# Edge softmax on 100 lanes of 1000 edges, carried values added by a mask product, the sum's logarithm spread

**Profiler page.** How to read it: one execution, slowest core, us unless ns; L and a number is a source line. 1 busy time by engine, 2 the same in 40 slices (tenths; PEclk the granted TensorE clock), 3 DMA queues, 4 the chain that set the end, 5 groups by cost and what they waited for, 6 DMA issues and landing times. The chain is left out here.

```text
span 3214.8 us, 47064 instructions
## 1 busy us (share of the span) xinstructions
PE 2135.3 (66%) x11572; PEld 1650.4 (51%) x11572; DVE 2097.2 (65%) x5561; ACT 1382.2 (43%) x3837; POOL 1905.4 (59%) x1547
## 2 busy tenths in 40 slices
PE   0665656653999963877777199997554443389883
PEld 0564655542666643867776066665422222366662
DVE  4665665647999965222222799996666776499891
ACT  0322322222666620434343066664055556377671
POOL 6677777711677632855661067764088885057777
PEclk9666666666999988767666599998866666588897
DMA  3676666721444468999997144444888886999971
GB/s 93 171 198 174 187 189 172 201 87 54 138 126 137 137 149 199 268 264 279 277 284 219 25 126 135 128 137 120 208 183 189 199 195 156 211 226 225 219 164 23
DMA packets 197476, 552.23 MB, mean 172 GB/s; under 512 B 109677, under 2 KB 117070, under 8 KB 178188
## 3 DMA queue, kind: packets, MB, share of 16 engines
q1 hardware_dynamic: 105638, 487.36, 56.4%
q0 software_dynamic: 89600, 62.77, 9.8%
q10 hardware_dynamic: 2150, 1.09, 0.1%
HBM read 344.39 MB, written 211.20 MB: 173 GB/s over the span
## 5 line engine op out<-in xcount | busy, mean ns | idle before, releaser
L797 POOL DMA_INDIRECT out_rows<-aggr_out_row,aggr_index x400 | 506.3, 1266 | 253.3 <-issue 162.3
L458 POOL DMA_INDIRECT first_pairs<-in_x,first_index x400 | 485.6, 1214 | 134.9 <-issue 116.1
L891 ACT ACTIVATE aggr_prod<-aggr_dst_v,aggr_alpha_c 125x96 f32<-125x96 f32 x1600 | 414.7, 342 | 291.0 <-PE aggr_dst_v L924 287.4
L1420 POOL DMA_INDIRECT out<-edges_final,edges_index x200 | 280.8, 1404 | 183.2 <-issue 171.2
L921 PE MATMUL aggr_src_v<-all_w_heads,aggr_xT 125*125 125x384 f32 x800 | 337.6, 504 | 18.8 <-DMA aggr_xT<-pairT 17.1
L1216 POOL DMA_INDIRECT nodes_src_row<-out_rows,nodes_index x200 | 300.1, 1500 | 73.8 <-issue 55.6
L1087 POOL DMA_INDIRECT second_row_edge<-out_rows,second_index x200 | 285.0, 1425 | 73.7 <-issue 55.7
L924 PE MATMUL aggr_dst_v<-all_w_heads,aggr_xT 125*125 125x384 f32 x800 | 326.1, 490 | 0.0
L1227 PE MATMUL nodes_dense<-nodes_resT,all_w_bar 96*96 96x500 f32 x200 | 141.8, 881 | 202.3 <-DMA nodes_resT<-x1T 202.3
L1139 DVE TENSOR_TENSOR second_resT_node<-second_resT_node,second_actT_node 96x2500 f32<-96x2500 f32 x20 | 55.3, 2764 | 305.6 <-ACT second_actT_node L1116 287.0
L853 DVE TENSOR_TENSOR aggr_prod<-aggr_src_v,aggr_alpha_c 125x384 f32<-125x384 f32 x400 | 222.2, 556 | 45.7 <-PE aggr_src_v L921 22.1
(11 more groups left out here) (229 smaller groups left out, 5520.7 us busy)
## 6 DMA issues: line engine op xcount, KB each, us to landing
aggr_xT<-pairT SPq DMA_DIRECT2D x40, 937.5 KB
norm_row<-out_rows SPq DMA_DIRECT2D x40, 840.0 KB
aggr_dst_row<-in_dst SPq DMA_DIRECT2D x40, 610.4 KB
h0T<-first_normT_node SPq DMA_DIRECT2D x20, 937.5 KB, 8.9
pairT<-first_normT_edge SPq DMA_DIRECT2D x20, 937.5 KB, 13.0
second_resT_node<-h0T SPq DMA_DIRECT2D x20, 937.5 KB
second_resT_edge<-pairT SPq DMA_DIRECT2D x20, 937.5 KB
x1T<-second_resT_node SPq DMA_DIRECT2D x20, 937.5 KB
```

The costliest lines, as they stand in the source:

```text
L458: pool.indirect_dma_start(pairs[b][:, j, :], None, A["x"], bass.IndirectOffsetOnAxis(index[b][:, j:j + 1], 0)).then_inc(gathered[b], 16)
L797: pool.indirect_dma_start(K.out[l][:, :], bass.IndirectOffsetOnAxis(index[b][:, j:j + 1], 0), out_row[b][:, j, :], None, bounds_check=N - ...
L891: last = nc.scalar.activation(prod[q][:, H + h, :], dst_v[s][0:P, h * D:(h + 1) * D], ACT.Copy, scale=alpha[b][:, H + h, j:j + 1])
L1420: pool.indirect_dma_start(K.y[:, :], bass.IndirectOffsetOnAxis(index[p][:, j:j + 1], 0), final[p][:, j, :], None, bounds_check=N - 1, oob_ ...
```

**Starting point.**

| what | before |
|---|---|
| time, three runs | 3223.2 us median (3207.22 to 3238.85) |
| profiled execution, time | 3216.53 us |
| profiled execution, span | 3214.8 us |
| VectorE busy | 2097.2 us (65%) |
| TensorE busy | 2135.3 us (66%) |
| bytes moved | 552.23 MB, mean 172 GB/s |

**Computes.**

```python
def _gat_layer(x, src, dst, W, a_src, a_dst, b):
    h = (x @ W).reshape(N, H, D)
    alpha_src = jnp.einsum('nhd,hd->nh', h, a_src)
    alpha_dst = jnp.einsum('nhd,hd->nh', h, a_dst)
    e = jax.nn.leaky_relu(alpha_src[src] + alpha_dst[dst], NEG_SLOPE)
    m = jax.ops.segment_max(e, dst, num_segments=N)
    p = jnp.exp(e - m[dst])
    denom = jax.ops.segment_sum(p, dst, num_segments=N)
    alpha = p / (denom[dst] + 1e-16)
    msg = h[src] * alpha[:, :, None]
    out = jax.ops.segment_sum(msg, dst, num_segments=N)
    return out.mean(axis=1) + b
# the message layer, on the output of the two attention layers
m = h[src] + edge_attr
aggr = jax.ops.segment_sum(m, dst, num_segments=N_NODES)
hidden = jax.nn.relu(aggr @ W1 + b1)
out = (1.0 + eps[0]) * h + hidden @ W2 + b2
```

**Modification.** The lanes become 100 of 1000 edges (4 heads by 25 blocks). After the link between lanes, the carried value is added to the first scan by one instruction with a mask, which is 1 as far as the lane's first segment reaches and is made once in the first stage. Layer 0 no longer spreads the destination logits from the segments' tails. The logarithm of the segment sum is spread and taken off the shifted logits, and a second exponential gives the weights; addition of TINY, reciprocal and the two products go. The lane of the destination logits is turned first, and VectorE starts when its inputs are there. Half of the copies back are VectorE's. During each softmax stage, ten chunks of `edge_attr` are copied from DRAM to DRAM into the layout in which the last stage reads them, and the stage waits for them; the last stage then reads pieces of 3840 bytes.

```diff
-LANES = H * CHUNKS
+BLOCKS = 25
+LANES, LANE_E = H * BLOCKS, E // BLOCKS
+LANE_T = LANE_E // P
...
+        back = slice(None, None, -1)
+        go.step(nc.vector.tensor_tensor_scan(K.within_f[:, :], K.cont_f[:, :], K.cont_f[:, :], 1.0, ALU.mult, ALU.mult))
+        nc.vector.tensor_tensor_scan(K.within_b[:, back], K.cont_b[:, back], K.cont_b[:, back], 1.0,
+                                     ALU.mult, ALU.mult).then_inc(self.flags_ready, 1)
+        go.step(nc.vector.tensor_scalar(K.within_p[:, :], K.within_f[:, :], BIG, -BIG, ALU.mult, ALU.add))
...
         sb, bank, sem = st.sb, st.bank, st.sem
-        LE = (LANES, EDGES_C)
+        LE = (LANES, LANE_E)
...
+        attr = K.attr.rearrange("(c j p) f -> c p j f", c=CHUNKS, p=P)
+        laid = K.attr_rows.rearrange("c p (j f) -> c p j f", j=ET)
...
+        ORDER = (1, 0, 2)
+        HALF = LANE_T // 2
+        SPREADS = 2 if l == 0 else 3
+        CHAIN = [scan, top, scan, total, scan][3 - SPREADS:]
+        FORWARD = [False, True, False, True, False][3 - SPREADS:]
+        LINKS = [links_b, links_m, links_b, links_f, links_b][3 - SPREADS:]
+        @block.sync
+        def _(sp):
+            half = CHUNKS // LAYERS
+            for c in range(l * half, (l + 1) * half):
+                dma_rows(sp, laid[c], attr[c], attr_laid)
+            sp.wait_ge(attr_laid, 32 * half)
...
             n = 0
-            for k in range(3):
-                j = 0
-                for cnt in FOUR:
+            for k in ORDER:
+                for half in range(2):
                     wait(pe, turn_used, n - 1)
-                    for q in range(cnt):
+                    for q in range(HALF):
...
-            for s in range(SCANS):
-                forward = s in (1, 3)
+            for s, (out, forward, links) in enumerate(zip(CHAIN, FORWARD, LINKS)):
                 pe.wait_ge(ends_ready, s + 1)
-                at = EDGES_C - 1 if forward else 0
-                nc.tensor.transpose(link_row[0:1, 0:LANES], scan[:, at:at + 1], K.eye[0:LANES, 0:LANES]).then_inc(row_done, 1)
+                at = LANE_E - 1 if forward else 0
+                nc.tensor.transpose(link_row[0:1, 0:LANES], out[:, at:at + 1], K.eye[0:LANES, 0:LANES]).then_inc(row_done, 1)
...
-            pe.wait_ge(alpha_ready, 1)
             for k, lanes in enumerate((prob, own_prob)):
+                pe.wait_ge(probs, 3 + k)
...
+                    for q in range(HALF):
+                        j = half * HALF + q
+                        last = nc.tensor.transpose((link_row, link_col, turned[0], turned[1])[2 * k + half][0:P, q * LANES:(q + 1) * LANES],
...
+            act.wait_ge(blank, 4)
+            nc.scalar.activation(spare[:, 0:1], tiny[0:1, :], ACT.Exp)
             for m, (out, in_) in enumerate(((prob, edge), (own_prob, own))):
                 act.wait_ge(shifted, m + 1)
                 nc.scalar.activation(out[:, :], in_[:, :], ACT.Exp).then_inc(probs, 1)
-            for m in range(4):
+            nc.scalar.activation(spare[:, 1:2], tiny[0:1, :], ACT.Ln)
+            act.wait_ge(summed, 1)
+            nc.scalar.activation(logs[:, :], total[:, :], ACT.Ln, bias=tiny[:, :]).then_inc(logs_ready, 1)
+            nc.scalar.activation(spare[:, 2:3], tiny[0:1, :], ACT.Exp)
+            for m, (out, in_) in enumerate(((prob, edge), (own_prob, own))):
+                act.wait_ge(shifted, m + 3)
+                nc.scalar.activation(out[:, :], in_[:, :], ACT.Exp).then_inc(probs, 1)
+            for m in (2, 3):
                 act.wait_ge(back_done, m + 1)
-                half = m % 2
-                dst = K.alpha[:, m // 2, :, :].rearrange("p l j -> p j l")[:, half * 5:half * 5 + 5, :]
-                nc.scalar.copy(dst, (link_row, link_col)[m % 2][0:P, 0:5 * LANES].rearrange("p (j l) -> p j l", j=5)).then_inc(back_used, 1)
+                out, in_ = unfold(m)
+                nc.scalar.copy(out, in_).then_inc(back_used, 1)
...
+            def run_scan(out, keep, data, within, block_keep, links, forward, op0, op1, none):
                 r = slice(None) if forward else slice(None, None, -1)
-                init = none
-                for again in range(2):
-                    ins = nc.vector.tensor_tensor_scan(out[:, r], keep[:, r], data[:, r], init, op0, op1)
-                    if again:
-                        go.step(ins)
-                        break
-                    ins.then_inc(ends_ready, 1)
-                    scans[0] += 1
-                    n = scans[0]
-                    dve.wait_ge(row_done, n)
-                    go.step(nc.vector.tensor_copy(ends[:, :], link_row[0:1, 0:LANES]))
-                    edge_at, body = (0, slice(1, LANES + 1)) if forward else (LANES, slice(0, LANES))
-                    go.step(nc.vector.memset(links[0:1, edge_at:edge_at + 1], none))
-                    nc.vector.tensor_tensor_scan(links[0:1, body][:, r], block_keep[0:1, r], ends[0:1, r], none,
-                                                 op0, op1).then_inc(links_ready, 1)
-                    dve.wait_ge(col_done, n)
-                    go.step(nc.vector.tensor_copy(start[:, :], link_col[0:LANES, 0:1]))
-                    init = start[:, 0:1]
+                nc.vector.tensor_tensor_scan(out[:, r], keep[:, r], data[:, r], none, op0, op1).then_inc(ends_ready, 1)
+                scans[0] += 1
+                n = scans[0]
+                body = slice(1, LANES + 1) if forward else slice(0, LANES)
+                dve.wait_ge(row_done, n)
+                nc.vector.tensor_tensor_scan(links[0:1, body][:, r], block_keep[0:1, r], link_row[0:1, 0:LANES][:, r], none,
+                                             op0, op1).then_inc(links_ready, 1)
+                dve.wait_ge(col_done, n)
+                go.step(nc.vector.tensor_copy(start[:, :], link_col[0:LANES, 0:1]))
+                return nc.vector.scalar_tensor_tensor(out[:, :], within[:, :], start[:, 0:1], out[:, :], op0, op1)
...
                 go.step(nc.vector.tensor_tensor(work[:, :], K.tail[:, :], data[:, :], ALU.mult))
-                run_scan(scan, K.cont_b, work, K.all_b, False, ALU.mult, ALU.add, 0.0)
-            dve.wait_ge(turn_used, 9)
-            from_tails(scan, lane[1])
-            for out, part in ((edge, 0), (own, 2)):
-                go.step(nc.vector.tensor_tensor(work[:, :], lane[part][:, :], scan[:, :], ALU.add))
+                go.step(run_scan(out, K.cont_b, work, K.within_b, K.all_b, links_b, False, ALU.mult, ALU.add, 0.0))
+            dve.wait_ge(turn_used, 2)
+            at_dst = lane[1]
+            if l > 0:
+                from_tails(scan, lane[1])
+                at_dst = scan
+            for out, part, n in ((edge, 0, 4), (own, 2, 6)):
+                dve.wait_ge(turn_used, n)
+                go.step(nc.vector.tensor_tensor(work[:, :], lane[part][:, :], at_dst[:, :], ALU.add))
                 go.step(nc.vector.scalar_tensor_tensor(out[:, :], work[:, :], SLOPE, work[:, :], ALU.mult, ALU.max))
             go.step(nc.vector.scalar_tensor_tensor(own[:, :], K.cont_b[:, :], -BIG, own[:, :], ALU.mult, ALU.add))
-            go.step(nc.vector.tensor_tensor(run_max[:, :], edge[:, :], own[:, :], ALU.max))
-            run_scan(scan, K.pen_f, run_max, K.all_pen, True, ALU.add, ALU.max, -BIG)
-            from_tails(scan, scan)
+            go.step(nc.vector.tensor_tensor(work[:, :], edge[:, :], own[:, :], ALU.max))
+            go.step(run_scan(top, K.pen_f, work, K.within_p, K.all_pen, links_m, True, ALU.add, ALU.max, -BIG))
+            from_tails(scan, top)
             nc.vector.tensor_tensor(edge[:, :], edge[:, :], scan[:, :], ALU.subtract).then_inc(shifted, 1)
             nc.vector.tensor_tensor(own[:, :], own[:, :], scan[:, :], ALU.subtract).then_inc(shifted, 1)
             dve.wait_ge(probs, 2)
-            go.step(nc.vector.tensor_tensor(run_sum[:, :], prob[:, :], own_prob[:, :], ALU.add))
-            run_scan(scan, K.cont_f, run_sum, K.all_f, True, ALU.mult, ALU.add, 0.0)
-            from_tails(scan, scan)
-            go.step(nc.vector.tensor_scalar(scan[:, :], scan[:, :], TINY, None, ALU.add))
-            go.step(nc.vector.reciprocal(work[:, :], scan[:, :]))
-            go.step(nc.vector.tensor_tensor(prob[:, :], prob[:, :], work[:, :], ALU.mult))
-            nc.vector.tensor_tensor(own_prob[:, :], own_prob[:, :], work[:, :], ALU.mult).then_inc(alpha_ready, 1)
+            go.step(nc.vector.tensor_tensor(work[:, :], prob[:, :], own_prob[:, :], ALU.add))
+            run_scan(total, K.cont_f, work, K.within_f, K.all_f, links_f, True, ALU.mult, ALU.add, 0.0).then_inc(summed, 1)
+            dve.wait_ge(logs_ready, 1)
+            from_tails(scan, logs)
+            nc.vector.tensor_tensor(edge[:, :], edge[:, :], scan[:, :], ALU.subtract).then_inc(shifted, 1)
+            nc.vector.tensor_tensor(own[:, :], own[:, :], scan[:, :], ALU.subtract).then_inc(shifted, 1)
+            for m in (0, 1):
+                dve.wait_ge(back_done, m + 1)
+                out, in_ = unfold(m)
```

(119 more changed lines are left out.)

**Effect.** Faster: a run takes 2.5% less time than it did.

| what | before | after |
|---|---|---|
| time, median | 3221.75 us (4 runs) | 3135.06 us (4 runs) |
| profiled execution, span | 3214.8 us | 3134.4 us |

The ratio is 0.9747, 95% interval [0.9713, 0.9781]: 81.5 us off 3221.75 us, between 71 and 92 (the two medians are 86.7 us apart).

The account below looks back on a forecast made before the run. VectorE was taken to bound the softmax stages before, the copy after, and full DMA with VectorE close behind the last stage. Savings of 42 us (21 a softmax stage) plus 25 us made 67 us: 3155 us, range 3105 to 3200.

Parts of the forecast that it names:

- The main mechanism: Softmax stages: VectorE alone sets the time, busy 18.2 of 20 us while DMA stands still; its path shortens by 32 us a stage.
- The arithmetic's path: Softmax stages: segmented scan from 7.1 to 4.7 us, VectorE's path from about 80 to 48 us a stage.
- layer 1 would hide its fifth scan: Softmax stage of layer 1: its fifth scan hides under the turning; the scans together save about 17 us a stage.
- The term for the reciprocal: Softmax stages: reciprocal of 7.96 us, addition and products go against one logarithm, one exponential, two subtractions: about 8 us.
- The copy as the end of the softmax stage: Softmax stages: copying 12,500 packets takes 58 us and ends the stage ten us after the arithmetic, leaving 21 us saved each.
- the price: Small packets of 384 bytes cost about 74 ns each, with large ones put at two thirds of the queue's 1458 engine-us.
- The last stage: 1250 small packets a chunk become 125 large ones; VectorE at 92% allows little over 1 us a chunk, 25 us in all.

**Why the prediction was right, and which of its terms were not.**

Forecast were 3155 us (3105 to 3200) and faster; measured were 3135.06 us and a ratio of 0.9747 [0.9713, 0.9781]. The main mechanism was right; that the total came out near is in part luck, as three errors of other terms partly cancel.

**The main cause.** The kernel is faster because the chain of VectorE's whole-tile operations with the short waits between them, which sets the time of the two softmax stages, became shorter: from first transpose to last copy the stages took 79.3 and 79.7 us before and 46.3 and 50.5 us after, 62 of the 80.4 us by which the profiled spans differ. Of these 62 us:

- 24 us are the fifth fewer elements in each lane (the kernel before with 100 lanes of 1000 alone: stages of 67.3 and 67.4 us);
- 9.4 us are the mask product of 1.26 us in place of a second scan of 2.30 us, nine times (with the second scan back the stages took 4.2 and 5.2 us more);
- 9.8 us are the logarithm's way in place of the reciprocal of 6.40 us (with the reciprocal back, 4.9 us more in each);
- the other 19 us are the rest: the spread that layer 0 no longer makes, links without their copy and fill, VectorE's start while lanes are still turned, and the shorter way back. These were not tried one by one. In the changed kernel, layer 0 without that spread takes 4.2 us less than layer 1 with it.

The first part was measured by adding it to the kernel before, the next two by taking them out of the changed kernel; the sum assumes that they do not act on each other.

**The arithmetic's path: right in size, with one step wrong.** The forecast cut a segmented scan from 7.1 to 4.7 us and VectorE's path from about 80 to 48 us a stage; measured were 4.8 us, and stages of 46.3 and 50.5 us, 33.0 and 29.2 us less where 32 was forecast for each. The wrong step is that layer 1 would hide its fifth scan while the lanes are still being turned. VectorE first used the destination logits 8.6 us after the first transpose in layer 1, against 4.4 us in layer 0, which has no such scan, and putting the second scans back cost layer 1 five times 1.04 us. The term for the reciprocal was about 8 us a stage; its own parts give 7 us (7.96 us, an addition and two products of 0.8 and 1.46 us each, less about 4.7 us), and the runs show 4.9 us at 1000 elements, besides the 1.6 us by which fewer elements shorten the reciprocal itself.

**The copy as the end of the softmax stage: wrong.** The forecast said that copying 12,500 pieces of 384 bytes from DRAM to DRAM takes 58 us at 74 ns each and gives 10 us a stage back. The copy ran at 24.5 ns a piece and was over in about 20 us; the changed kernel without the copy had stages of 46.3 and 50.5 us, the same as with it. So 20 us that the sum had given back were never lost. The step that failed is the price: the last stage's queue time was divided on the guess that large pieces take two thirds of it, and no row bore that out (and a third of the 1458 engine-us that it read, over its 6,300 small pieces, is 77 ns, not 74). In the packet records of the stretch that it read, 3000 to 3100 us of the kernel before, the 6,255 pieces of 384 bytes took 246 of the 1458 engine-us, a sixth, and 39.3 ns each; the larger ones took nearly all the rest. The Trainium skill, "DMA: Bandwidth & Descriptors", section "Specifications", asks for at least 512 bytes for line rate and says that an engine reads, modifies and writes below that. The traces agree in the last stage, where in the kernel before the pieces of 384 bytes moved 9.2 bytes per ns of engine time and those of 3840 bytes 15.1. They do not in the copy, where pieces of 384 bytes moved 15.4, as fast per byte. What happens inside an engine no run here shows, nor whether the copy's pieces are cheaper because they stay in DRAM or because nothing else runs beside them.

**The last stage: right in direction, half in size.** The forecast was 25 us from fewer, larger pieces. The kernel before with this part alone was 12 us faster (0.9963 [0.9940, 0.9986]). In the profiles the last stage took 482.4 us on average with small pieces (four kernels) and 475.3 us with large ones (four kernels), 7 us apart. The two profiles of before and after show nothing of it (472.8 and 475.3 us), since a single one with small pieces scatters by 10 us and more. The same wrong price made this term too large. That it gains at all agrees with the packet records. Over the whole last stage the hardware queue's packets took 5869 engine-us on average in the four kernels with small pieces and 5603 in the four with large ones, for the same bytes: 266 less, which over 16 engines that are full for most of the stage is, as an estimate, 17 us. A piece of 384 bytes took 41.6 to 48.4 ns there, not 74. SyncE's queue also spent 6.2 us (median) on issuing a chunk's small pieces before and 0.39 us on the large ones after; whether that costs anything by itself was not tried.

**The first stage: not in the forecast.** It looked for nothing there, and 11 to 16 us came from it. Before, VectorE stood for 29.57 us until 62.96 us, waiting for the lanes' rows; after, it began at 36.35 us. The loads of 19 rows of 5000 bytes had become loads of 24 rows of 4000 bytes. With the loads of 19 rows cut into 16 and 3 and nothing else changed, in the kernel before, VectorE began at 38.56 us and the kernel took 3201.6 us, 0.9939 [0.9911, 0.9967] of before. The Trainium skill, "DMA: Bandwidth & Descriptors", section "Why a DMA increments its semaphore by 16 and not by 1", says that a transfer runs on the largest number of engines, up to 16, that divides the slowest dimension of both sides: that is 1 for 19 rows and 12 for 24. The row of before agrees, with the queue at 7.7% of 16 engines, little more than one engine, from 36 to 50 us.

Put together, 62 us (softmax), 11 to 16 (first stage) and 5 to 19 (last stage) are 78 to 97 us, which overlaps the 71 to 92 us of the ratio's interval. The forecast's 67 us were 42 (softmax), 0 (first stage) and 25 (last stage): two errors of the same price, 20 us too little and 13 too much, and one stage overlooked.

**What to carry to other kernels.**

In a stage where one engine works through whole tiles in turn, the sum of its rows and of the waits between them is the time, and here single edits were priced to within about 1 us; there, spread the elements over more partitions first, then replace a repeated scan with a mask product. Look also at the changed shape of every load: here loads of 19 rows kept little more than one DMA engine's time busy, and cutting them into 16 + 3 rows took 24 us off the wait. Price small DMA pieces from the rows of packets of their own size, in a stretch like the one where they will run (here 25 ns alone and 42 to 48 ns in a crowded stage), and never from what is left over of a mixed queue after a guess.

**What the runs showed of the hardware that was not expected.**

- DRAM-to-DRAM copies in pieces of 384 bytes ran at 24.5 ns a piece and engine, 226 GB/s over 16 engines. Loads of the same 384 bytes in the crowded last stage took 41.6 to 48.4 ns, by kernel, while 3840 bytes took 255 to 286 ns there.
- The operations of VectorE repeat to a few ns between kernels (2241 ns for the same scan in the changed kernel and in the kernel before with 100 lanes), so the softmax stages of two kernels with the same arithmetic agree within 0.6 us, while the last stage, full of DMA, took 472.8 to 490.2 us.
- VectorE reached the lanes 24 to 27 us earlier, but the first logits copy came only 10 to 13 us earlier and the first stage ended 11 to 16 us earlier. In the changed kernel VectorE then waited 11.69 us for gathered rows (`first_pairs`).
